# Score matmuls on one head's 32 rows instead of block-diagonal keys

## The edit

The keys stay as one tile `KT` (`RKT` for the past), 128 partitions for four heads, and each score matmul takes the 32 partitions of its head from queries and keys. The block-diagonal tiles, their clearing by GpSimd, their filling by DMA and the waits for both are gone. `mx` takes heads in the order 2, 3, 0, 1, while `st` still takes 0, 1, 2, 3. The other tiles keep their addresses.

```diff
-DIRECT = ((0, 0), (1, 0), (1, 1))
+MAX_ORDER = (2, 3, 0, 1)
...
         for t in range(4):
-            for j in range(4):
+            for j in MAX_ORDER:
                 do("mx", l, u, t, j)
                 yield
...
     def leftovers():
 
-        for j in range(4):
-            do("zKbd", j)
-        yield
         do("zQK")
+        yield
...
-        for g in range(4):
-            for j in range(4):
-                yield from wait(2)
-                do("zRK", g, j)
...
-        RKbd = at("RKbd", [128, 4, 4, 512], F32R, fw0)
+        RKT = at("RKT", [128, 4, 512], F32R, fw0)
...
-        Kbd = [sb(f"Kbd{i}", [128, 4, 512], F32R) for i in range(3)]
+        top[0] += 24576
+        KT = [at(f"KT{i}", [128, 512], F32R, kbd0 + 2048 * i) for i in range(3)]
...
-                    for j in range(4):
-                        r = slice(32 * j, 32 * j + 32)
-                        e.dma_start(Kbd[i3][r, j, :].bitcast(F32), Ksb[i][r, :].bitcast(F32)).then_inc(kbd_in[i3], 16)
...
-                    evict(ph, Ksb[u % 2][:, :])
+                    if keys_before[l, u] is not None:
+                        m, v = keys_before[l, u]
+                        act.wait_ge(st_full, n_st["st", m, v, 3, 3] + 1)
+                    evict(ph, KT[u % 3][:, :])
...
                     n = 128 * (t + 1) if l == 0 else 512
-                    kb = RKbd[:, g] if kind == "rec" else Kbd[u % 3]
+                    kt = RKT[:, g, :] if kind == "rec" else KT[u % 3]
+                    r = slice(32 * j, 32 * j + 32)
                     pe.wait_ge(*taken(("qT", l, u)))
...
-                    ins = nc.tensor.matmul(bank(ph)[:, 0:n], Qa[u % 2][:, t * 128:(t + 1) * 128], kb[:, j, 0:n],
-                                           start=True, stop=True)
-                    ins.then_inc(mx_full, 1)
+                    pe.wait_ge(*taken(("pastK", g) if kind == "rec" else ("kT", l, u)))
+                    nc.tensor.matmul(bank(ph)[:, 0:n], Qa[u % 2][r, t * 128:(t + 1) * 128], kt[r, 0:n],
+                                     start=True, stop=True).then_inc(mx_full, 1)
...
-                    nc.tensor.matmul(st[s % NST][:, q0:512], kb[:, j, c * 128:(c + 1) * 128], Qb[u % 2][:, q0:512],
+                    nc.tensor.matmul(st[s % NST][:, q0:512], kt[r, c * 128:(c + 1) * 128], Qb[u % 2][r, q0:512],
                                      start=True, stop=True).then_inc(st_full, 1)
```

More of the change, by code:

```diff
@@ L138, in clearing @@
     def clearing():
-        for what in ("QK1", "Va1", "Kbd2"):
+        for what in ("QK1", "Va1"):
             do("clear", what)
             yield from wait(3)
+        do("later")
         yield from wait(12)
@@ L322, in leftovers @@
     def leftovers():
-        for j in range(4):
-            do("zKbd", j)
+        do("zQK")
         yield
-        do("zQK")
         for q in (1, 2):
@@ L398, in plan @@
     do("xh", 0, 0)
-    do("clear", "Kbd0")
-    do("clear", "Kbd1")
     do("hT", 0, 0)
@@ L546, in program @@
         ksb0 = top[0]
-        Ksb = [sb(f"Ksb{i}", [128, 512], F32R) for i in range(2)]
+        top[0] += 4096
         xh0 = top[0]
@@ L691, in program @@
         n_add = {ph: n for n, ph in enumerate(p for p in order if p[0] == "norm" and units[p[1]][p[2]][0] == "rec")}
[L692 to L696, removed]
+        key_units = [(l, u) for l in range(2) for u, unit in enumerate(units[l]) if unit[0] != "rec"]
+        keys_before = {(l, u): next(((m, v) for m, v in key_units[:n][::-1] if v % 3 == u % 3), None)
+                       for n, (l, u) in enumerate(key_units)}
         def earlier(ph, names, same):
             return next((p for p in order[:spot_of[ph]][::-1] if p[0] in names and same(p)), None)
[L702 to L709, removed]
         def filled(ph):
@@ L725, in program @@
         zeroed = [sem(f"zeroed{l}") for l in range(2)]
-        kbd_in = [sem(f"kbd_in{i}") for i in range(3)]
-        rkbd_in = [sem(f"rkbd_in{i}") for i in range(2)]
         xs_in = [[sem(f"xs_in{l}{i}") for i in range(4)] for l in range(2)]
@@ L747, in program @@
         dve_step, pool_step = sem("dve_step"), sem("pool_step")
-        kbd_put, first_keys = sem("kbd_put"), sem("first_keys")
+        first_keys = sem("first_keys")
         rows_set, squares_done = sem("rows_set"), sem("squares_done")
-        z_qk, z_v, z_kbd, z_ones, z_zero = sem("z_qk"), sem("z_v"), sem("z_kbd"), sem("z_ones"), sem("z_zero")
-        qk_copied, z_rk, z_past, kdup_done = sem("qk_copied"), sem("z_rk"), sem("z_past"), sem("kdup_done")
+        z_qk, z_v, z_ones, z_zero = sem("z_qk"), sem("z_v"), sem("z_ones"), sem("z_zero")
+        qk_copied, z_past, kdup_done = sem("qk_copied"), sem("z_past"), sem("kdup_done")
         block = ctx.enter_context(nc.Block())
@@ L828, in _ @@
                     load("rms", rmsw, d["rmsw"])
-                elif what == "clear" and a[0] == "Kbd2":
+                elif what == "later":
                     load("wqkv1", wqkv[1][:, :], d["wqkv1"])
@@ L870, in _ @@
                                 d["past"].rearrange("q o (c p) n -> p (q o c) n", p=128)).then_inc(ld["past"], 16)
[L871 to L877, removed]
                 elif what == "w1":
@@ L941, in _ @@
                         clear_qk(1).then_inc(z_qk, 1)
-                    elif a[0] == "Va1":
+                    else:
                         clear_va(1)
-                    else:
-                        pool.wait_ge(xh_done, 1)
-                        e.memset(Kbd[int(a[0][3])][:, :, :].bitcast(F32), 0.0).then_inc(z_kbd, 1)
                 elif what == "qkv2":
@@ L985, in _ @@
                                     channel_multiplier=-1).then_inc(cut_done, 1)
-                elif what in ("zKbd", "zQK", "zRK"):
+                elif what == "zQK":
                     pool.wait_ge(y_full, before(ph, "output"))
@@ L991, in _ @@
                     pool.wait_ge(mx_full, before(ph, "mx"))
[L992 to L997, removed]
+                    clear_qk(1).then_inc(z_qk, 1)
                 elif what == "past0":
@@ L1074, in _ @@
                     evict(ph, modB[l][b][:, :])
[L1075 to L1088, removed]
                 elif what == "kT":
                     l, u = a
[L1091 to L1095, removed]
-                    evict(ph, Ksb[u % 2][:, :])
+                    if keys_before[l, u] is not None:
+                        m, v = keys_before[l, u]
+                        act.wait_ge(st_full, n_st["st", m, v, 3, 3] + 1)
+                    evict(ph, KT[u % 3][:, :])
                 elif what == "pastK":
                     g, = a
-                    gone = ksb_let_go(ph)
-                    act.wait_ge(gone[0], gone[1])
-                    evict(ph, Ksb[g % 2][:, :])
+                    experts_over()
+                    evict(ph, RKT[:, g, :])
                 elif what == "qT":
@@ L1104, in _ @@
                     if u >= 2:
-                        act.wait_ge(mx_full, n_mx["mx", l, u - 2, 3, 3] + 1)
+                        act.wait_ge(mx_full, n_mx["mx", l, u - 2, 3, MAX_ORDER[3]] + 1)
                     elif (l, u) == (1, 1):
@@ L1644, in _ @@
                     n = 128 * (t + 1) if l == 0 else 512
-                    if t == 0 and j == 0 and n_mcol["mcol", l, u] >= 2:
+                    if t == 0 and j == MAX_ORDER[0] and n_mcol["mcol", l, u] >= 2:
                         dve.wait_ge(mcol_done, n_mcol["mcol", l, u] - 1)
@@ L1661, in _ @@
                     dve.wait_ge(qk_copied, qk_ready(l, k))
-                    dve.wait_ge(mx_red, n_mx["mx", l, u, 3, 3] + 1)
+                    dve.wait_ge(mx_red, n_mx["mx", l, u, 3, MAX_ORDER[3]] + 1)
                     if kind == "rec":
@@ L1730, in _ @@
                         hT_free(ph)
+                    if (l, b) == (0, 2):
+                        for m in range(2):
+                            dve.wait_ge(zeroed[m], 16 * sum(part[0] == m for part in ZERO_PARTS))
                     settle()
@@ L1768, in _ @@
                         dve.wait_ge(pv_half, FFN_PV[l])
[L1769 to L1773, removed]
                     e.memset(r["sums"][:, :, 0:4], 0.0)
@@ L1938, in _ @@
                         dve.wait_ge(misc_full, filled(("oT0", 2)))
-                        for u in (14, 15):
-                            dve.wait_ge(kbd_in[u % 3], 64 * (kbd_no[0, u] + 1))
                     else:
```

## The computation

```python
# layer 0 (causal)
dots = jnp.einsum('bhid,bhjd->bhij', q, k) * scale
dots = jnp.where(causal_mask, -jnp.inf, dots)
attn = jax.nn.softmax(dots, axis=-1)
out = jnp.einsum('bhij,bhjd->bhid', attn, v)
...
# layer 1: self-attention, then over the past states
scores = jnp.einsum('bhsd,bhtd->bhst', q, k) * SCALE
attn = jax.nn.softmax(scores, axis=-1)
...
rscores = jnp.einsum('bhsd,pbhtd->pbhst', rq, rk) * SCALE
rattn = jax.nn.softmax(rscores, axis=-1)
rctx = jnp.einsum('pbhst,pbhtd->pbhsd', rattn, rv)
```

## Baseline

| | before |
|---|---|
| time of the profiled execution | 1068.4 us |
| its span | 1066.4 us |
| TensorE matmul (PE) | 970.8 us, 91% |
| TensorE weight load (PEld) | 646.2 us, 61% |
| VectorE (DVE) | 789.5 us, 74% |
| ScalarE (ACT) | 591.4 us, 55% |
| GpSimd (POOL) | 229.2 us, 21% |
| mean granted TensorE clock | 0.944 |
| chain that ended last | PE 66%, DVE 20%, POOL 4%, ACT 3% |

### Its profile

How to read it: one execution, slowest core, us unless ns; L and a number is a source line. 1 busy time by engine, 2 the same in 40 slices (tenths; PEclk the granted TensorE clock), 3 DMA queues, 4 the chain that set the end, 5 groups by cost and what they waited for, 6 DMA issues and landing times.

```text
span 1066.4 us, 17558 instructions
## 1 busy us (share of the span) xinstructions
PE 970.8 (91%) x5970; PEld 646.2 (61%) x5970; DVE 789.5 (74%) x2196; ACT 591.4 (55%) x1270; POOL 229.2 (21%) x360
## 2 busy tenths in 40 slices
PE   7889998879778989999999999999899898989991
PEld 6555665555668755555555555555555453989991
DVE  6888887776455597778888788968878783766673
ACT  2466665455545445767677676766657546333330
POOL 6132323254113134000000100001041111130163
PEclk9899998898989869999999999999999979999996
DMA  4234310010121011110000000000070001111122
GB/s 126 86 98 136 101 40 21 11 50 11 38 68 46 21 30 26 35 40 2 1 11 21 11 1 2 21 20 1 1 264 13 1 8 54 44 48 53 41 77 67
DMA packets 56497, 46.50 MB, mean 44 GB/s; under 512 B 6742, under 2 KB 46038, under 8 KB 56408
## 3 DMA queue, kind: packets, MB, share of 16 engines
q1 hardware_dynamic: 41960, 33.77, 11.2%
q0 software_dynamic: 3072, 6.30, 1.9%
q10 hardware_dynamic: 11376, 5.32, 1.7%
HBM read 22.55 MB, written 14.16 MB: 34 GB/s over the span
## 4 chain that ended last, share of the span: by engine, by line
PE 66%; DVE 20%; POOL 4%; issue 4%; ACT 3%; DMA 1%; DVEq 1%; another core or an unknown queue 0%; ACTq 0%; SPq 0%; POOLq 0%
PE st L1346 14%; PE pv L1368 13%; PE ring L1332 12%; PE ring L1249 7%; PE ring L1469 4%; DVE ring L1653 4%; PE st L1456 3%; PE ring L1299 2%; PE ring L1260 2%; PE st L1462 2%; DVE M L1656 2%; PE pv L1462 1%; DVE M L1649 1%; POOL G L1041 1%; PE st L1449 1%
## 5 line engine op out<-in xcount | busy, mean ns | idle before, releaser
L1123 ACT ACTIVATE Et<-st 128x512 f32<-128x512 f32 (+3 forms) x768 | 381.2, 548 | 216.9 <-PE st L1346 212.5
L1332 PE MATMUL ring<-Kbd,Qa 128*128 128x512 f32 (+3 forms) x512 | 203.6, 416 | 17.6 <-DVE M L1653 7.8
L1346 PE MATMUL st<-Qb,Kbd 128*128 128x512 f32 (+3 forms) x512 | 197.1, 400 | 4.3 <-ACT Et L1123 4.1
L1656 DVE TENSOR_REDUCE M<-ring 128x1 f32<-128x512 f32 x256 | 164.0, 684 | 38.6 <-PE ring L1332 37.0
L1649 DVE TENSOR_REDUCE M<-ring 128x2 f32<-128x512 f32 x256 | 163.0, 683 | 29.4 <-PE ring L1332 27.8
L1346 PEld LDWEIGHTS st<-Qb,Kbd 128*128 128x128 f32 x512 | 97.3, 195 | 89.3 <-ACT Et L1123 65.1
L1332 PEld LDWEIGHTS ring<-Kbd,Qa 128*128 128x128 f32 x512 | 100.6, 200 | 61.6 <-DVE M L1656 15.8
L1653 DVE CUSTOM_DVE_ANT_0 ring<-ring,maskw 128x128 f32<-128x128 f32 (+3 forms) x256 | 120.6, 511 | 22.2 <-PE ring L1332 21.1
L1368 PE MATMUL pv<-Et,Va 128*32 128x512 f32 (+3 forms) x1024 | 120.7, 532 | 0.8 <-POOL Et L984 0.8
L1332 PE MATMUL ring<-RKbd,Qa 128*128 128x512 f32 x256 | 109.6, 436 | 7.1 <-DVE M L1649 5.9
L1346 PE MATMUL st<-Qb,RKbd 128*128 128x512 f32 x256 | 107.1, 434 | 2.4 <-ACT Et L1123 2.2
(11 more groups left out here) (222 smaller groups left out, 1273.7 us busy)
## 6 DMA issues: line engine op xcount, KB each, us to landing
Kbd<-Ksb SPq DMA_DIRECT2D x116, 64.0 KB, 2.0
Yd<-Yt ACTq DMA_DIRECT2D x76, 64.0 KB
Xs<-Xd SPq DMA_DIRECT2D x16, 256.0 KB, 3.0
L1W<-in_L1W SPq DMA_DIRECT2D x2, 2048.0 KB, 11.9
Xd<-zero SPq DMA_DIRECT2D x6, 512.0 KB, 3.5
W<-in_L0W SPq DMA_DIRECT2D x8, 258.0 KB, 3.6
W<-in_L0W SPq DMA_DIRECT2D x8, 256.0 KB, 3.9
Xd<-zero SPq DMA_DIRECT2D x4, 448.0 KB, 4.4
```

The lines of the kernel that those rows point to most:

```text
L1123: e.activation(Et[s // 2 % 4][:, j % 2, q0:512], st[s % NST][:, q0:512], ACT.Exp, scale=SCALE).then_inc(exp_done, 1)
L1332: ins = nc.tensor.matmul(bank(ph)[:, 0:n], Qa[u % 2][:, t * 128:(t + 1) * 128], kb[:, j, 0:n], start=True, stop=True)
L1346: nc.tensor.matmul(st[s % NST][:, q0:512], kb[:, j, c * 128:(c + 1) * 128], Qb[u % 2][:, q0:512], start=True, stop=True).then_inc(st_full, 1)
L1656: e.tensor_reduce(M[i][:, t, j, 0:1], bank(ph)[:, 0:n], AX.X, ALU.max).then_inc(mx_red, 1)
```

## A guess before measuring

TensorE was taken to set the pace before the change, VectorE in layer 1's attention after it. Savings of 36 us in layer 1 and 16 us in layer 0 gave 1068 - 52 = 1016 us, range 970 to 1090.

## Measured

Change in run time: +4.6%.

The changed kernel takes 1125.01 us (median of 10 runs, 1108.15 to 1138.89) against 1067.59 us (10 runs, 1062.43 to 1070.53): slower, ratio 1.0456 with a 95% interval of 1.0402 to 1.0509. The profiled execution took 1119.1 us, its span is 1117.4 us, and its mean granted TensorE clock is 0.799 instead of 0.944.

What follows compares the result with a forecast made beforehand.

Steps and rivals of the forecast that it cites:

- full clock after the change: Layer 1's attention: TensorE's remaining work, about 80 us per 100, was counted without any fall of its clock from 1.00.
- The main sum: Whole kernel: 36 us saved in layer 1's attention and 16 us in layer 0, so 1068 - 52 = 1016 us.
- A lower clock: Layer 1's attention: at 0.70, TensorE's 80 us become 114, adding 63 us, to about 1130 us; chance of slower 0.24.
- TensorE less filled: Reason for the slower ending: TensorE with less work is granted a lower clock, as in layer 0 at 0.94.
- the overlap: Layer 1's score matmuls: four heads side by side, 0.124 us apiece, 216 in 27 us, 23 us less per 100.
- layer 1's gain: Layer 1's attention, some 450 us: VectorE limits at 93% occupancy, 92 us per 100, saving 36 us.
- layer 0's gain: Layer 0, VectorE 78.85 and TensorE 92.51 busy per 100 us: perhaps 6% of 260 us, saving 16 us.
- the keys' handling: Copies and clearing of block-diagonal keys: taken to lie off the limiting path, counted as nothing.

## Afterwards

### Why the prediction was wrong

**The main cause.** With score matmuls (queries times keys) on 32 rows instead of 128, TensorE is granted its half clock far more often: the mean fell from 0.944 to 0.799, in layer 0's attention from 0.94 to 0.61. That stretch became 50 us longer (first expert matmul at 322.5 instead of 272.2 us), which is the whole loss of the profiled run (1119.1 against 1068.4 us). One run shows that the clock is the cause and doesn't just accompany the loss: with three full-size matmuls added ahead of each group of query and key transposes, about 99 us of additional TensorE work, the clock rose to 0.894, layer 0's attention ended 21 us earlier, and the whole kernel took 1130.0 us against 1125.0. Another shows that the clock was not lost to waiting: with every score matmul on the same 32 rows, so that none runs beside another and TensorE is as full as before the change, the kernel took 1526.0 us at clocks of 0.612 to 0.657, and a stretch of 50 us without a gap in TensorE's records had 0.50.

**The step that failed: full clock after the change.** The main sum took 80 us of TensorE work per 100 us at full clock, so that VectorE would set the pace. The clock measured 0.799 on the mean, and 0.61 in layer 0's attention. A lower clock was named as the way to end slower, with a chance of 0.24, at about 1130 us, which lay outside the prediction's own range of 970 to 1090. That this is near the 1125.0 measured is luck, since the loss was put in the wrong place: into layer 1, at 0.70. Layer 1 had 0.86 and was even 5.7 us shorter; layer 0 had 0.61 and lost 50 us. The reason given, TensorE less filled, is not what the records show either: in layer 0 it was busy 97.89 of 100 us at 0.61. What changed there is how many rows the score matmuls use.

**What held: the overlap, nearly in full.** Four score matmuls start within 0.01 us, the next after 0.34 us, where four took 0.92 before. That is 0.085 us apiece, where the forecast needed 0.124, but only in groups of four, and many groups are of two. The forecast left TensorE 80 us of work per 100 in layer 1; over the 20 units of layer 1's attention (one batch and four heads each) that had the full clock before and after, it fell from 311.5 to 265.3 us in 313.0, so to 85 per 100.

**What held at full clock only: layer 1's gain.** The forecast was 92 us per 100, with VectorE at 93% as the limit. One unit at full clock went from 13.97 to 12.05 us with VectorE busy 11.19 of it (93%). The 20 units went from 313.0 to 282.2 us, 90 per 100 and so a little better than forecast, but VectorE was busy 85% and TensorE 94% of them: VectorE was not their limit throughout. The other 11 units, each with part of its time at half clock, took most of it back, with 214.9 us instead of 191.9: the stretch gained 5.7 us, not the 36 that were forecast on a stretch taken as 450 us (it was 539).

**What is not seen at full clock either: layer 0's gain.** 16 us were forecast from the busy shares of VectorE and TensorE. The changed kernel had hardly any full clock there, so its gain can't be read directly. Where score matmuls overlapped two at a time and layer 0 had the full clock for a while, there was none: seven units in a row took 91.34 us on 64 rows against 91.47 before, five units 62.53 us on 32 rows against 62.51. TensorE's busy time hardly fell in them (86.43 us against 87.50 in the seven), so the 92.51 busy us of 100 were no sign that time could be had there. What paces these units, and whether four at a time would have shortened them, is not shown.

**What was rightly left out: the keys' handling.** Only the matmuls changed, with the old copies and clearing kept, gave 1143.6 us (1124.2 to 1166.2), no better than the whole change, so the loss is theirs. Whether the copies' removal is worth anything in itself, these runs don't tell.

How the clock goes with the rows, from the profiled executions (the time is that of the same execution):

| score matmuls | clock, whole | layer 0's attention | time, us |
|---|---|---|---|
| 128 rows, one at a time | 0.944 | 0.94 | 1068.4 |
| 64 rows, two side by side | 0.893 | 0.80 | 1076.3 |
| 32 rows, up to four side by side (the change) | 0.799 | 0.61 | 1119.1 |
| the same with the old keys and copies | 0.754 | 0.55 | 1166.2 |
| the same as the change, three full-size matmuls added per group | 0.894 | 0.87 | 1121.2 |
| the same as the change, eight added | 0.939 | 0.94 | 1221.2 |
| 32 rows, plain order, two side by side | 0.800 | 0.68 | 1160.6 |
| 32 rows, one at a time | 0.612 | 0.52 | 1557.8 |

What the runs don't settle is by what rule the clock is granted: they tie it to the rows that the score matmuls use, and in layer 1 a fall also followed a wait of 1.72 us.

### What to carry to other kernels

A matmul on fewer rows is cheaper only if its neighbours run beside it and the granted clock holds; read the clock of each stretch before and after, since at half clock the rest of TensorE's work is stretched too (eight value products took 1.86 us instead of 0.99). Work that looks wasted, such as the zero rows of a block-diagonal operand, can be what keeps the clock up: here 64 rows took nearly the time of 128, and 32 rows took 5% more. A gain forecast from one engine's busy share needs a unit in which that engine is shown to be waited for, and a clock assumed for it is a term of the sum like any other.

### What the runs showed of the hardware that was not expected

The clock can stay at half while TensorE's records have no gap: 50.00 busy us of 50 at 0.50, with the score matmuls on 32 rows, one after another. The Trainium skill, page "TensorE: Matmul & The Clock Gate", section "What's actually happening", says that the gate is set by how busy TensorE has been recently; if busy is read as the busy time of the records, this measurement differs, and it decides.

Added work can be nearly free: about 99 us of full-size matmuls lengthened the changed kernel by 5 us in the median, or 16 us by the ratios to the kernel before.
